# Weight casts gated by the shared expert's spans, the last expert cast by sixteen small transfers, and the last stage's early loads in two halves

**Profiler page.** One profiled execution on the slowest core, in us unless ns is written; L12 is line 12 of the kernel. 1 busy time (PEld: TensorE's weight loads), 2 busy tenths in 40 slices (PEclk: granted clock), 3 DMA queues, 4 the chain that ended last, 5 costly groups with the idle time before them and its releaser, 6 DMA issues.

```text
span 1566.1 us, 19044 instructions; the slowest of 8 cores (1546.3 to 1566.1 us)
## 1 busy us (share of the span) xinstructions
PE 1186.1 (76%) x6405; PEld 552.3 (35%) x6405; DVE 643.6 (41%) x1252; ACT 520.3 (33%) x568; POOL 247.7 (16%) x270
## 2 busy tenths in 40 slices
PE   0677888697644998339988999999999999995000
PEld 0232333232211443114434555555555555552000
DVE  4147588687866726101111222222222222220688
ACT  1147879679843531001211111121111111120112
POOL 3000000000000010000002333333333333310430
PEclk9799899898865999769999999999999999998555
DMA  9999999999894779996389415263653185139894
GB/s 250 146 108 114 107 113 110 123 117 123 165 148 106 159 159 169 120 122 96 88 208 259 165 46 213 109 220 97 249 220 129 54 343 198 45 143 355 289 318 162
DMA packets 60365, 253.13 MB, mean 162 GB/s; under 512 B 24910, under 2 KB 25294, under 8 KB 52816
## 3 DMA queue, kind: packets, MB, share of 16 engines
q0 software_dynamic: 37712, 168.07, 58.3%
q1 hardware_dynamic: 20256, 79.66, 14.0%
q10 hardware_dynamic: 2304, 4.20, 0.7%
HBM read 536.99 MB, written 110.36 MB: 413 GB/s over the span
## 4 chain that ended last, share of the span: by engine, by line
PE 59%; DVE 11%; DMA 10%; ACT 8%; issue 5%; DVEq 4%; another core or an unknown queue 3%; POOL 0%; ACTq 0%; POOLq 0%; SPq 0%
PE po L740 11%; PE pg L710 11%; PE pu L716 11%; ACT arg L815 4%; PE pg L659 4%; PE psc L510 4%; PE pu L666 4%; DMA wbuf<-wb,idxw 3%; PE po L678 3%; DMA ysh_d<-yo 3%; PE pq L483 3%; PE pq L494 2%; DMA wrtb<-wrt 2%; DVE arg L976 2%
## 5 line engine op out<-in xcount | busy, mean ns | idle before, releaser
L815 ACT ACTIVATE arg<-arg 128x2048 bf16<-128x2048 bf16 x128 | 237.7, 1902 | 47.7 <-DVE arg L976 47.4
L873 ACT ACTIVATE sg<-pg 128x512 bf16<-128x512 f32 x161 | 92.1, 573 | 397.6 <-PE pg L710 292.1
L710 PE MATMUL pg<-wbuf,xT 128*128 128x512 bf16 (+1 forms) x936 | 206.2, 363 | 8.0 <-DMA wbuf<-wb,idxw 6.9
L392 POOL DMA_INDIRECT wbuf<-wb,idxw x148 | 146.3, 989 | 407.9 <-PE pu L716 238.1
L510 PE MATMUL psc<-arg,vspb 128*16 128x512 bf16 x512 | 148.2, 420 | 76.2 <-ACT arg L815 75.9
L716 PE MATMUL pu<-wbuf,xT 128*128 128x512 bf16 (+1 forms) x936 | 205.0, 362 | 0.0
L740 PE MATMUL po<-wbuf,hT 128*128 128x512 bf16 x858 | 194.2, 383 | 11.6 <-DMA wbuf<-wb,idxw 11.6
L1392 DVE TENSOR_TENSOR hb<-sg,pu 128x512 bf16<-128x512 bf16 (+1 forms) x117 | 75.3, 644 | 297.9 <-PE pu L716 297.9
L880 ACT ACTIVATE yo<-po 128x512 f32<-128x512 f32 x110 | 65.4, 598 | 344.9 <-PE po L740 219.0
L976 DVE TENSOR_TENSOR arg<-pjw,qw 128x2048 bf16<-128x2048 bf16 x128 | 154.5, 1223 | 48.4 <-PE psc L510 44.7
L716 PEld LDWEIGHTS pu<-wbuf,xT 128*128 128x128 bf16 x936 | 91.8, 98 | 94.5 <-issue 1.3
(11 more groups left out here) (185 smaller groups left out, 1039.8 us busy)
## 6 DMA issues: line engine op xcount, KB each, us to landing
wb<-wp POOLq DMA_DIRECT2D x12, 2048.0 KB, 163.6
eo_d<-yo SPq DMA_DIRECT2D x39, 512.0 KB, 3.1
wb<-wp POOLq DMA_DIRECT2D x6, 2816.0 KB, 188.4
wbuf<-wp POOLq DMA_DIRECT2D x6, 2048.0 KB, 19.7
wb<-wp POOLq DMA_DIRECT2D x6, 1536.0 KB, 162.4
wbuf<-wp POOLq DMA_DIRECT2D x3, 2816.0 KB, 38.4
x<-x SPq DMA_DIRECT2D x4, 2048.0 KB, 22.8
x_d<-x SPq DMA_DIRECT2D x16, 512.0 KB, 33.9
```

Of the source, the lines that this page charges most:

```text
L392: e.indirect_dma_start(out=wbuf[b][:, PBASE[q]:PBASE[q] + PIECE[q]], out_offset=None, in_=d_wb[q][0:n * 128, :], in_offset=bass.IndirectOf ...
L710: r = e.matmul(pg[n % 2][:, 0:w], xT[j % 2][:, k * 128:(k + 1) * 128], wbuf[buf_of(j)][:, o:o + w], start=(k == 0), stop=(k == HC - 1))
L815: e.activation(arg[n % NARG][:], arg[n % NARG][:], AF.Tanh).then_inc(S["s_tanh"], 1)
```

**Old kernel.**

| | before |
|---|---|
| median of three runs | 1574.07 us (1566.5 to 1577.12) |
| profiled execution, its own time | 1567.77 us |
| its span (core 1, the slowest; the others 1546.3 to 1563.6) | 1566.1 us |
| busy TensorE / VectorE / ScalarE | 1186.1 / 643.6 / 520.3 us |
| DMA, mean over the span | 162 GB/s |
| 626 to 665, 665 to 705, 705 to 744 us: DMA busy in tenths, GB/s | 9, 9, 6; 120, 122, 96 |
| 1420 to 1440 us: DMA share, TensorE busy, granted clock | 1.01, 7.50 us, 0.68 |
| 1460 to 1480 and 1480 to 1500 us: DMA share | 0.98, 0.99 |
| 1500 to 1566 us: DMA share, VectorE busy | 0.64, 55.06 us |

**Reference program.**

```python
# layer 0, attention part: n = layernorm(x)
q, proj = n @ w1, pad(n) @ w2
score   = tanh(proj[window] + q) @ v              # 16 scores per token
x = x + layernorm(softmax(score) . n[window])
# mixture of experts: n = layernorm(x), E = 8, top 2, I = 1408
cw = top-2 of softmax(n @ w_router.T), renormalised
y  = sum_e cw[e] * ((silu(n @ wg[e]) * (n @ wu[e])) @ wd[e])
y += (silu(n @ wg_s) * (n @ wu_s)) @ wd_s         # shared expert
x  = x + layernorm(y)
```

**Patch.** Casts of row 4's last piece and of row 5, issued until now in one go before the first span's gate, wait for `t_u` (22 and 33 gate and up products done, the end of that part of spans 1 and 2); row 5's last piece goes behind the last piece of `cast_in(1, R_LAST, ...)`. The bf16 copy of the last expert in memory, stored until now from buffer 1 by SyncE, is made by sixteen casts of 32 rows, one in each of blocks 8 to 23. Only blocks from 32 on may load it. The early loads of the last stage (tiles 0 to 7) are issued after block 37 and block 38, four tiles each, and wait until the last block's weights are in, where all eight followed block 36.

```diff
+K_LAST = 16
@@ sync_program
-            def store_weights(row, q, sem):
-                e.dma_start(out=d_wb[q][row * 128:(row + 1) * 128, :],
-                            in_=wbuf[1][:, PBASE[q]:PBASE[q] + PIECE[q]]).then_inc(S[f"{sem}{q}"], 16)
             for m in range(M1):
-                for q in {M0 - 1: (0,), M0: (1, 2), M0 + 1: (3,)}.get(m, ()):
-                    e.wait_ge(S[f"lw{q}_1"], 16)
-                    store_weights(R_LAST, q, "st_l")
...
-                if m == M1 - 3:
+                if m == M1 - 2:
                     e.wait_ge(S["t_o"], 2 * (m + 1))
                     e.wait_ge(S["st_y0"], 16 * (M0 // 2))
                     e.wait_ge(S["st_y1"], 16 * (M0 // 2))
-                    for f in range(8):
+                    e.wait_ge(S["lw3_1"], 16 * (NJ - NA))
+                if m >= M1 - 2:
+                    for f in range(4) if m == M1 - 2 else range(4, 8):
                         load_ysh(f)
                         load_x2(f)
@@ gpsimd_program
+            def cast_last(k):
+                q, r0 = k // 4, R_LAST * 128 + k % 4 * 32
+                e.dma_start(out=d_wb[q][r0:r0 + 32, :].rearrange("p (c j) -> (p c) j", j=1024),
+                            in_=d_wp[q][r0:r0 + 32, :].rearrange("p (c j) -> (p c) j", j=1024)).then_inc(
+                    S["cv_6"], 16)
@@ load(s, q)
-                n = 2 * i if i <= 3 else NCAST + 1
+                n = 2 * i if i <= 3 else NCAST if i < K_LAST else NCAST + 1
...
-                if s == 3:
-                    e.wait_ge(S[f"st_l{q}"], 16)
+                if s == 2 * K_LAST and q == 0:
+                    e.wait_ge(S["cv_6"], 16 * 4 * NP)
@@ gpsimd_program, after attention
             for q in range(NP):
                 cast_in(0, R_FIRST, q, f"ld_e{q}")
-            cast(NCAST - 2, 3)
-            for q in range(NP):
-                cast(NCAST - 1, q)
             e.wait_ge(S["t_u"], IC)
...
             for j in range(3):
                 gather(j)
+            e.wait_ge(S["t_u"], 2 * IC)
+            cast(NCAST - 2, 3)
+            cast(NCAST - 1, 0)
+            e.wait_ge(S["t_u"], 3 * IC)
+            cast(NCAST - 1, 1)
+            cast(NCAST - 1, 2)
             for q in range(3):
                 e.wait_ge(S["t_u"], N0 - IC + min(4 * q + 4, IC))
                 cast_in(1, R_LAST, q, f"lw{q}_1")
             e.wait_ge(S["t_o"], 2 * M0)
             cast_in(1, R_LAST, 3, "lw3_1")
+            cast(NCAST - 1, 3)
             e.wait_ge(S["v_tab"], 1)
             for s in range(NJ):
...
+                if 8 <= s < 8 + 4 * NP:
+                    cast_last(s - 8)
```

More of the change, by code:

```diff
@@ L75 @@
     "v_nmx", "s_exp", "v_ub", "t_utr", "v_wtb", "t_band", "v_bev", "s_z", "v_x2", "st_x2",
-    "cv_0", "cv_1", "cv_2", "cv_3", "cv_4", "cv_5_0", "cv_5_1", "cv_5_2", "cv_5_3",
-    "st_l0", "st_l1", "st_l2", "st_l3",
+    "cv_0", "cv_1", "cv_2", "cv_3", "cv_4", "cv_5_0", "cv_5_1", "cv_5_2", "cv_5_3", "cv_6",
     "ld_s0", "ld_s1", "ld_s2", "ld_s3", "ld_e0", "ld_e1", "ld_e2", "ld_e3",
```

**Outcome.** The edit hardly moved the run time (+0.45%).

The changed kernel is slower by about half a per cent: ratio to the kernel before 1.0045, 95% interval 1.0024 to 1.0066. The profiled execution took 1575.6 us; its slowest core is now core 3, with a span of 1574.1 us, where core 1 was the slowest.

A forecast was written before the change was run, and what follows sets the result against it. TensorE was taken to set the pace through the shared expert and 39 expert blocks, VectorE in the last stage. 1574 - 5 + 9 - 11 = 1567, taken as 1564 because the first wait may shrink; range 1543 to 1582 us.

The forecast's parts named there:

- the wait of 27.8 us stays, that of 21.8 goes, a new one of about 17 comes: 5 us gained: Shared expert: TensorE's 27.8 us wait stays, 21.8 goes after span 1; new wait of about 17 after span 2; 5 gained.
- 9 us lost: Start of the experts: last cast piece, 2.8 MB or about 25 us, queued ahead of first block loads; 9 lost.
- should fit in the slack of the blocks: Expert blocks: the sixteen small casts take about 5 us each and fit in the slack; no term in the sum.
- the strongest way to the other side: Slower case, 1588 us: late cast and small casts cost 15 more than allowed, last stage starves; slower by over 1%: 0.13.
- 16 us saved, 5 given back: Last block and last stage: holding early loads back saves 16 us, 8 MB moved into last stage costs 5; 11 left.
- The 8 us for the last load: Last block's down weights: 15.50 us on the slow core, 7.71 on core 2; holding early loads back saves about 8.
- at the block's first piece: Last block's first piece: holding the early loads back saves 5 us, part of the 16.

**Why the prediction was wrong in its direction.**

The main cause of the outcome: the gates on the casts do gain 19 to 29 us, by core, by the end of the shared expert, and three other parts of the same change pay all of it back and a little more. With all three taken away the kernel ran 1.3% faster than before (1549.6 us against 1569.11, and 17.3 us faster in the mean of the cores). The forecast had the sign of one of the three wrong and put another at nothing:

| part of the change | forecast, us | found, mean of the cores, us | found by |
|---|---|---|---|
| gates on the casts | 5 gained | 23.8 gained | end of the shared expert in the two profiles |
| last piece of row 5 cast ahead of the block loads | 9 lost | 14.9 lost | moving that cast into block 1: 1564.68 us |
| sixteen small casts | nothing | 6.3 lost; 23.0 on core 3, 14.4 on core 4 | leaving them out: 1569.16 us |
| early loads held back to the last stage | 11 gained | 8.5 lost | putting them back after block 36: 1565.57 us |

The forecast was 1564 us, 0.6% faster than a starting value of 1574 that three runs gave; eleven runs put the kernel before at 1568.35 and the changed one at 1576.41, 0.45% slower by the ratio. The direction was missed at the last two rows: the early loads are 19.5 us a core off, and the small casts make core 3, one of the fast cores before, the slowest. That the time still lay inside the stated range of 1543 to 1582 is luck: the gates gained some 19 us more than was forecast and covered most of it. Step by step:

- **Shared expert: "the wait of 27.8 us stays, that of 21.8 goes, a new one of about 17 comes: 5 us gained".** The shared expert runs in four spans, counted from 0. The step that failed is where the first casts start. The gate reads as "at the end of span 1's gate and up part", but in GpSimd's program it stands behind the wait for the token lists. The casts went out at 643 us, when span 1's down products had ended, so span 1 had no wait. Issued at 623 us instead, they brought back a wait of 27.2 us in span 1, and the time went to 1597.51 us. The new wait in span 2 was 28 to 33 us and not 17. The second pair of pieces (3.6 MB) followed the first (4.9 MB) by only 33 us; at some 9 us per MB the two together last about 76 us from 643, and core 3's DMA share fell only at 720. The mechanism of the forecast was right: casts in memory cost TensorE where they overlap the stores of down products, because the buffers `yo` are not free until the stores have landed.
- **Start of the blocks: "9 us lost" to the cast that stands in the same queue ahead of the first loads.** The wait ahead of block 2 grew from 4 to 6 us to 17 to 24, so 11 to 18 us were lost. The mechanism was right (one queue, served in order); the term was sized at about half to three quarters of what it was. The load of before was read as landing just as block 2 wanted it, but core 1 had already waited 5.8 us for it:

```profile
PE pg L710 <- DMA wbuf<-wb,idxw: 6.9, 3, 5.8
```

- **Small casts: "should fit in the slack of the blocks", so nothing in the sum.** False on four cores of eight, and costly on two. On core 3 neighbouring reloads already filled the DMA for 19 us (share 0.98 without the casts), and with casts between their pieces TensorE waited 7.3 and 2.1 us, and 5.8 us more at 1225, with the clock at 0.85 and 0.88 in the stretches of the first two. The forecast named this as part of the strongest way to the other side.
- **End: "16 us saved, 5 given back".** Both halves failed. The wait ahead of the last down products shrank by 2.5 to 6 us on the cores that reload the last block, and by about 5 on the others, and the distance from the last down products to the first sum grew by 7 to 14. The 8 us for the last load came from core 2, whose load of 7.71 us was taken as the undisturbed time of a real reload; but core 2 reloads nothing there, and in the changed kernel it has no such wait at all. On core 1 the same load still left TensorE waiting 9.1 us with the early loads away. The 5 us "at the block's first piece" came from a load of 11.28 us in the chain of waits, during which TensorE was busy with the block before, so there was nothing to gain. And what was given back was mis-sized: holding the loads back leaves the DMA of core 3 at shares of 0.14 and 0.01 from 1410 to 1430 us, and moves them to where it is at 0.98. The two misreadings in stretches, core 1 before (TensorE busy throughout) and core 2 of the changed kernel (0 GB/s while the last block's load is out):

```profile
1399.00:1410.00 11.00, 11.00 (x70) 5.87 (x68) 1.99 (x5) 2.29 (x4) 1.98 (x2) 1.00 0.98 380
```

```profile
1400.00:1410.00 10.00, 9.95 (x49) 4.64 (x49) 1.64 (x3) 1.79 (x3) 0.21 (x1) 1.00 0.01 0
```

The three costs, each taken away alone, add to 29.7 us in the mean of the cores; together they gave 24.1. What the changed kernel also dropped, 8.6 MB of weight stores of the kernel before, is in none of these rows: no run shows what they cost by themselves, so the 1.3% belongs to the gates and to their absence together.

On how a cast in memory starves a store, the page "DMA: Bandwidth & Descriptors" of the Trainium skill, section "Queues, rings and completion order", says that each DMA engine goes round the queues that have work, a packet at a time. The trace agrees in so far as a store does move on beside the casts: on core 1 before, one landed 39.00 us after its issue, at 668 us, while the DMA share stayed at 0.84 or more up to 730. The median output store of a block took 3.1 us there. How large a packet of either queue was, which would say whether turns explain all of it, no run here shows.

**What to carry to other kernels.**

A gate in a queue's program takes effect only behind every wait ahead of it: read the issue times of the neighbouring instructions, not the semaphore's count alone. Put bulk casts where no small store or load gates an engine within their length, and never two of them ahead of a load that the next block wants. A transfer taken off a crowded moment has to land in an idle one; here a stretch with the DMA at 0.14 and less was given up for one at 0.98. Before one core's transfer is taken as the undisturbed time of another's, see from the GB/s of the stretch that it moved the same data. And one change can hold a gain of 20 us and more and three losses that hide it: time its parts apart.

**What the runs showed that had not been expected.**

An indirect load that moves nothing is not free: it lands only when what stands ahead in its queue has gone. Block 2's on core 3 landed 42.85 us after its issue behind two casting transfers, in a stretch in which the DMA moved about 6 MB in all (175 and 118 GB/s over 43 us), where a full reload alone is 8.6. On core 2 before, one took 7.71 us beside other queues' loads. Casts in memory slow a 0.5 MB store of another queue from about 3 us to 36 to 41. And a short wait for expert weights costs more than its length: after 7.26 us the 22 down products took 7.42 us and after 5.83 us 7.80, where 4.91 is usual, with the granted clock below full speed in these stretches; after 2.06 us they took the usual 4.91.
